# Edge blocks of a graph layer taken by pairs in the last program of a four-layer kernel

## The diff under test

Two blocks (a pair p = blocks 2p and 2p + 1) are now handled together. One call of `messages` weighs both, one `add_sum` adds both sums; each of their operations has twice the elements. The look-ups of both (18 matmuls) stand together, and so do the sums of both (18 matmuls). Quarters 1 and 3 weigh a pair and sum it on TensorE; quarters 2 and 4 add the pair's sums and make the one-hots of the next pair. On TensorE the look-ups stand between experts 2 and 3 and behind expert 6. `split`, `oh` and `oht` hold one pair. `messages` and `add_sum` are also called by an earlier program, as before, for one block.

```diff
@@ -1069,22 +1069,23 @@
 
 def messages(v, me, looked, got, look, split):
 
+    n = look.shape[1]
     high = high_halves(split)
     msg, left, last = (split[:, :, a, :] for a in range(PARTS))
-    me.link(v.tensor_reduce(look[:, :, :], looked.rearrange("p (c a h) -> p c h a", c=GC, a=PARTS), AX.X, ALU.add))
+    me.link(v.tensor_reduce(look[:, :, :], looked.rearrange("p (c a h) -> p c h a", c=n, a=PARTS), AX.X, ALU.add))
     me.link(v.tensor_tensor(look[:, :, :], look[:, :, :], got[:, :, HC + HEADS:TAB], ALU.mult))
     me.link(v.tensor_tensor(msg[:, :, HC:ROW], look[:, :, :], got[:, :, HC:HC + HEADS], ALU.max))
     me.link(v.tensor_tensor(msg[:, :, 0:HC].rearrange("p c (h f) -> p c h f", f=CH),
                             got[:, :, 0:HC].rearrange("p c (h f) -> p c h f", f=CH),
-                            over(msg[:, :, HC:ROW].unsqueeze(3), [P, GC, HEADS, CH]), ALU.mult))
+                            over(msg[:, :, HC:ROW].unsqueeze(3), [P, n, HEADS, CH]), ALU.mult))
     me.link(v.tensor_tensor(left, msg, high[:, :, 0, :], ALU.subtract))
     return v.tensor_tensor(last, left, high[:, :, 1, :], ALU.subtract)
 
 
 def add_sum(v, me, summed, added, here):
-    me.link(v.tensor_reduce(added[:, :], summed.rearrange("p (a f) -> p f a", a=PARTS), AX.X, ALU.add))
-    here = here.rearrange("p a f -> p (a f)")
-    return v.tensor_tensor(here, here, added[:, :], ALU.add)
+    n = here.shape[1]
+    me.link(v.tensor_reduce(added[:, 0:n, :], summed.rearrange("p (u a f) -> p u f a", u=n, a=PARTS), AX.X, ALU.add))
+    return v.tensor_tensor(here, here, added[:, 0:n, :], ALU.add)
 
 
 def edge_tables(nc, w, sorted_src, sorted_dst, rest_keys, rest_sums, rest_far, tables, table, keep):
...
@@ -1482,6 +1483,8 @@
     N = TB * P
     LOOK = PARTS * HEADS
     SUM = PARTS * ROW
+    SUMS = 2 * GC * LOOK
+    PAIRS = tiles // 2
     QUAD = 2
     AHEAD = 8
     QT = QUAD * TB
...
@@ -1513,9 +1516,9 @@
         node_col = s.sb("node_col", [P, P, GC], BF16)
         oh = s.sb("oh", [P, 2, P, GC], BF16)
         oht = s.sb("oht", [P, 2, GROUP], BF16)
-        look = s.sb("look", [P, GC, HEADS])
-        split = s.sb("split", [P, 2, GC, PARTS, ROW])
-        added = s.sb("added", [P, ROW])
+        look = s.sb("look", [P, 2 * GC, HEADS])
+        split = s.sb("split", [P, 2 * GC, PARTS, ROW])
+        added = s.sb("added", [P, 2, ROW])
         b_gat = s.sb("b_gat", [P, HC])
         gamma = s.sb("gamma", [P, HC])
         beta = s.sb("beta", [P, HC])
...
@@ -1648,7 +1651,7 @@
             def window(b):
                 at = sp.value_load(first[0:1, 0, b:b + 1], min_val=0, max_val=n_edges)
                 if b > 1:
-                    sp.wait_ge(oh_ready, b - 1)
+                    sp.wait_ge(oh_ready, b // 2)
                 sp.dma_start(wide[:, b % 2, :], sorted_dst[bass.ds(at, GROUP), :]
                              .rearrange("n o -> o n").broadcast_to([P, GROUP])).then_inc(wide_in[b % 2], 16)
...
@@ -1743,7 +1746,7 @@
             for b in range(tiles):
                 if b >= RING:
 
-                    pool.wait_ge(msg_ready, b - RING + 1)
+                    pool.wait_ge(msg_ready, (b - RING) // 2 + 1)
                 pool.wait_ge(rows_in[b % AHEAD], 32 * (b // AHEAD) + 32)
 
                 n = E1 * ((b - RING - 2) // 4 - QUAD - 2) + 2 * ((b - RING - 2) % 4)
...
@@ -1764,25 +1767,28 @@
         def _(pe):
             pe.wait_ge(consts, 9)
 
-            def look_up(b):
-                pe.wait_ge(oh_ready, b + 1)
-                for c in range(GC):
-                    mm = pe.matmul(b_att[b % 2][:, LOOK * c:LOOK * c + LOOK],
-                                   oht[:, b % 2, :].rearrange("p (n c) -> p c n", c=GC)[:, c, :],
-                                   far_parts[:, b, :, :].rearrange("p a h -> p (a h)"), start=True, stop=True)
+            def look_up(p):
+                if not 0 <= p < PAIRS:
+                    return
+                pe.wait_ge(oh_ready, p + 1)
+                for u in range(2):
+                    for c in range(GC):
+                        at = LOOK * (GC * u + c)
+                        mm = pe.matmul(b_att[p % 2][:, at:at + LOOK],
+                                       oht[:, u, :].rearrange("p (n c) -> p c n", c=GC)[:, c, :],
+                                       far_parts[:, 2 * p + u, :, :].rearrange("p a h -> p (a h)"), start=True, stop=True)
                 mm.then_inc(look_done, 1)
 
-            def attend(b):
-                if has_block(b):
-                    pe.wait_ge(msg_ready, b + 1)
+            def attend(p):
+                if not 0 <= p < PAIRS:
+                    return
+                pe.wait_ge(msg_ready, p + 1)
+                for u in range(2):
                     for c in range(GC):
-                        mm = pe.matmul(b_att[b % 2][:, GC * LOOK:GC * LOOK + SUM], oh[:, b % 2, :, c],
-                                       high_halves(split[:, b % 2, :, :, :])[:, c, :, :]
-                                       .rearrange("p a f -> p (a f)"),
+                        mm = pe.matmul(b_att[p % 2][:, SUMS + SUM * u:SUMS + SUM * u + SUM], oh[:, u, :, c],
+                                       high_halves(split[:, :, :, :])[:, GC * u + c, :, :].rearrange("p a f -> p (a f)"),
                                        start=(c == 0), stop=(c == GC - 1))
-                    mm.then_inc(sum_done, 1)
-                if b >= 0 and has_block(b + 1):
-                    look_up(b + 1)
+                mm.then_inc(sum_done, 1)
 
             def up(g, e):
                 n = g * E1 + e
...
@@ -1896,21 +1902,19 @@
                                    start=True, stop=True)
                 mm.then_inc(logit_done, 1)
 
-            look_up(0)
             for i in range(-1, LAST):
-                b, m, t, f = 4 * i + 2, i - QUAD, i - QUAD - 1, i - QUAD - 2
+                p, m, t, f = 2 * i + 1, i - QUAD, i - QUAD - 1, i - QUAD - 2
                 if i == QUAD:
                     pe.wait_ge(weights, 208)
                 apply_att(t)
                 turn_gates(0, m)
-                attend(b)
+                attend(p)
                 if i < 1:
                     for n in (0, 1):
                         count_rest(8 * i + 8 + n)
                 bias(0, m)
 
                 expert(f, 0)
-                attend(b + 1)
                 if i < 1:
                     for n in (2, 3):
                         count_rest(8 * i + 8 + n)
...
@@ -1918,8 +1922,9 @@
                 turn_gates(1, f)
 
                 expert(f, 2, lambda: turn_x2(t))
+                look_up(p + 1)
                 expert(f, 3, lambda: logits(t))
-                attend(b + 2)
+                attend(p + 1)
                 if i < 1:
                     for n in (4, 5):
                         count_rest(8 * i + 8 + n)
...
@@ -1930,7 +1935,7 @@
                 expert(f, 5)
                 project(m)
                 expert(f, 6)
-                attend(b + 3)
+                look_up(p + 2)
                 if i < 1:
                     for n in (6, 7):
                         count_rest(8 * i + 8 + n)
...
@@ -2076,25 +2081,36 @@
                                               over(base_no[:, k:m].unsqueeze(2), [P, m - k, GC]), ALU.subtract))
                 edge.wait()
 
-            def hots(b):
-                v.tensor_tensor(oh[:, b % 2, :, :], node_col[:, :, :], over(low[:, b, :].unsqueeze(1), [P, P, GC]),
-                                ALU.is_equal)
-                v.wait_ge(wide_in[b % 2], 16 * (b // 2) + 16)
-                v.tensor_scalar(oht[:, b % 2, :], wide[:, b % 2, :], node_no[:, b:b + 1], None, ALU.is_equal)\
-                    .then_inc(oh_ready, 1)
-
-            def attend(b):
-                if has_block(b):
-                    v.wait_ge(look_done, b + 1)
+            def hots(p):
+                if not 0 <= p < PAIRS:
+                    return
+                after(v, sum_done, p)
+                for u in range(2):
+                    b = 2 * p + u
+                    edge.mark(v.tensor_tensor(oh[:, u, :, :], node_col[:, :, :],
+                                              over(low[:, b, :].unsqueeze(1), [P, P, GC]), ALU.is_equal))
+                    v.wait_ge(wide_in[u], 16 * p + 16)
+                    ins = v.tensor_scalar(oht[:, u, :], wide[:, u, :], node_no[:, b:b + 1], None, ALU.is_equal)
+                    if u == 0:
+                        edge.mark(ins)
+                edge.wait()
+                ins.then_inc(oh_ready, 1)
+
+            def weigh_edges(p):
+                if not 0 <= p < PAIRS:
+                    return
+                v.wait_ge(look_done, p + 1)
+                for b in (2 * p, 2 * p + 1):
                     v.wait_ge(gathered[b % RING], (16 * GC) * (b // RING + 1))
-                    messages(v, edge, b_att[b % 2][:, 0:GC * LOOK], got[:, b % RING, :, :], look,
-                             split[:, b % 2, :, :, :]).then_inc(msg_ready, 1)
-                if has_block(b - 1):
```

(33 more changed lines are left out.)

## What the kernel has to compute

```python
x = x + gnn0(layernorm(x), adj)
x = x + ffn0(layernorm(x), edge_index)
x = x + gnn1(layernorm(x), adj)
x = x + ffn1(layernorm(x))        # 8 experts, 128 -> 256 -> 128, all of them, two with a weight

# ffn0: 4 heads of 4 channels
h = (x_flat @ W_gat).reshape(M, 4, 4)
e = leaky_relu(a_src[src] + a_dst[dst], 0.2)
ee = exp(e - segment_max(e, dst)[dst])
alpha = ee / (segment_sum(ee, dst)[dst] + 1e-16)
agg = segment_sum(h[src] * alpha[:, :, None], dst) + b_gat
scores = layernorm(agg).reshape(M, 4, 4).mean(1)
g = softmax(top2(scores))
out = sum(g[e] * (gelu(x @ W1[e] + b1[e]) @ W2[e] + b2[e]) for e in range(4))
```

## The kernel as it stood

| | before |
|---|---|
| median of 3 runs | 3262.24 us (3258.65 to 3263.87) |
| the profiled execution, its own time | 3254.32 us |
| its span | 3252.6 us |
| PE busy, whole span | 2508.0 us (77%) |
| DVE busy, whole span | 2500.0 us (77%) |
| ACT busy, whole span | 1730.7 us (53%) |
| POOL busy, whole span | 1165.2 us (36%) |
| PE busy, 2324 to 2532 us (208 us) | 176.99 us |
| DVE busy, same stretch | 172.40 us |
| ACT busy, same stretch | 123.41 us |
| granted TensorE clock, same stretch | 0.89 |

### Profiler output for the unedited kernel

The page is one execution under the profiler, slowest core; times in us unless marked ns, Lnnn a source line. Parts: engine busy times, 40 slices in busy tenths (PEclk is TensorE's granted clock), DMA queues, the critical chain, the costliest instruction groups (busy, mean ns, idle before and its releaser), DMA issues.

```text
span 3252.6 us, 48907 instructions
## 1 busy us (share of the span) xinstructions
PE 2508.0 (77%) x15405; PEld 1870.6 (58%) x15406; DVE 2500.0 (77%) x7322; ACT 1730.7 (53%) x3052; POOL 1165.2 (36%) x1205
## 2 busy tenths in 40 slices
PE   0788888888888884122588888888888888888889
PEld 0566666666666662122466666666666666666666
DVE  7878877877687864455788888888878888888764
ACT  0556656665665661022365656565656565656544
POOL 0000000000000000477777666666666666666100
PEclk7899999998998996555699998988888989899899
DMA  2011111111111102333333433333333333334200
GB/s 95 26 46 52 43 43 52 46 52 40 40 40 40 46 27 71 95 59 75 91 87 84 96 72 90 78 89 72 93 74 88 78 76 91 89 78 95 56 14 11
DMA packets 228555, 210.48 MB, mean 65 GB/s; under 512 B 70780, under 2 KB 160584, under 8 KB 227656
## 3 DMA queue, kind: packets, MB, share of 16 engines
q1 hardware_dynamic: 190008, 190.83, 19.8%
q0 software_dynamic: 37280, 14.38, 5.5%
q10 hardware_dynamic: 1008, 2.15, 0.2%
HBM read 159.49 MB, written 47.74 MB: 64 GB/s over the span
## 4 chain that ended last, share of the span: by engine, by line
PE 24%; DVE 23%; POOL 6%; issue 5%; DVEq 0%; ACT 0%; DMA 0%; POOLq 0%
PE lay_b_y L1803 11%; PE lay_b_z L1794 9%; DVE keep_x L2178 6%; POOL lay_got L1756 6%; DVE lay_xn L2213 2%; DVE lay_stats L2202 2%; PE lay_b_b L1845 1%; PE lay_b_att L1770 1%; DVE lay_oht L2083 1%; DVE lay_oh L2080 1%; PE lay_b_g L1895 1%; PE lay_b_att L1779 1%; PE lay_b_g L1863 1%; DVE lay_split L1080 1%; DVE keep_x L2251 1%
## 5 line engine op out<-in xcount | busy, mean ns | idle before, releaser
L1756 POOL DMA_INDIRECT lay_got<-node_table,lay_idx x1152 | 1140.7, 990 | 534.1 <-issue 313.8
L1803 PEld LDWEIGHTS lay_b_y<-lay_w,lay_hid 128*128 128x128 f32 x4096 | 533.7, 205 | 159.9 <-issue 127.6
L1803 PE MATMUL lay_b_y<-lay_w,lay_hid 128*128 128x128 f32 x4096 | 541.2, 289 | 45.5 <-DVE keep_x L2178 45.4
L1948 ACT ACTIVATE lay_hid<-lay_b_z,lay_b 128x512 f32<-128x512 f32 x512 | 338.4, 683 | 430.1 <-PE lay_b_z L1794 429.4
L1794 PE MATMUL lay_b_z<-lay_xin,lay_w 128*128 128x512 f32 x1024 | 559.7, 674 | 5.2 <-ACT lay_hid L1948 5.2
L886 POOL MEMSET find_no_src<- 128x9 int32 x1 | 0.1, 107 | 1243.4 <-POOLq L48 1243.4
L2178 DVE SCALAR_TENSOR_TENSOR keep_x<-lay_b_y,lay_gates,keep_x 128x128 f32<-128x128 f32 x1024 | 287.5, 343 | 191.2 <-PE lay_b_y L1803 171.4
L2026 ACT ACTIVATE lay_unused<-lay_hub_wide,lay_halves 128x1152 bf16<-128x1152 uint16 x256 | 320.0, 1250 | 108.1 <-DMA lay_hub_wide<-sorted_dst 103.9
L468 PE MATMUL front_b_h<-front_xt,front_m 128*128 128x512 f32 x512 | 274.0, 667 | 59.5 <-ACT front_act_m L578 30.9
L1794 PEld LDWEIGHTS lay_b_z<-lay_xin,lay_w 128*128 128x128 f32 x1024 | 197.5, 214 | 161.8 <-issue 149.0
L224 DVE TENSOR_TENSOR sort_keys<-sort_keys 128x1024 f32<-128x1024 f32 (+2 forms) x182 | 257.5, 1415 | 42.3 <-ACT sort_keys L546 39.8
(11 more groups left out here) (396 smaller groups left out, 4231.5 us busy)
## 6 DMA issues: line engine op xcount, KB each, us to landing
lay_wide<-sorted_dst SPq DMA_DIRECT2D x128, 288.0 KB
lay_hub_wide<-sorted_dst SPq DMA_DIRECT2D x128, 288.0 KB, 3.6
made<-front_y SPq DMA_DIRECT2D x128, 256.0 KB, 2.0
lay_y<-made SPq DMA_DIRECT2D x32, 1024.0 KB
lay_got<-node_table,lay_idx POOLq DMA_INDIRECT x1152
front_adj<-in_adj SPq DMA_DIRECT2D x32, 256.0 KB, 3.0
keep_x<-in_x SPq DMA_DIRECT2D x32, 256.0 KB, 3.4
lay_adj<-in_adj SPq DMA_DIRECT2D x32, 256.0 KB, 4.8
```

The costliest lines, as they stand in the source:

```text
L1756: pool.indirect_dma_start(out=got[:, b % RING, c, :], out_offset=None, in_=table, in_offset=bass.IndirectOffsetOnAxis(ap=idx[:, b % AHEAD, ...
L1803: mm = pe.matmul(b_y[n % 2][:, P * j:P * j + P], hid[n % 2][:, c, P * j:P * j + P], w2[:, e * HK + c, :], start=(c == 0), stop=(c == HK - 1))
L1948: act.activation(hid[n % 2][:, c, :], b_z[c][:, :], ACT.Gelu, bias=b1[:, e * HK + c:e * HK + c + 1]).then_inc(hid_ready, 1)
```

## Measured

The edit cost 1.1% of the run time.

| | before | after |
|---|---|---|
| median | 3260.44 us (6 runs) | 3295.27 us (3289.63 to 3303.47, 6 runs) |
| ratio to before | | 1.0107, 95% interval 1.0091 to 1.0123 |
| profiled execution, own time | 3254.32 us | 3289.01 us |
| its span | 3252.6 us | 3287.3 us |

The change made the kernel 1.1% slower, 35 us. The page of the kernel after, part 1: busy time, share of the span and instructions of each engine.

A forecast was written before the change was run, and what follows sets the result against it. Bound within each step: VectorE in the first two quarters, TensorE's chain from the third. 28 steps at -0.4 us give -11, the first steps some -3: 3262 - 14 = 3248 us, 8 in 10 between 3222 and 3275.

The forecast's parts named there:

- VectorE's saving: First half of a step, where VectorE is the bound: eight operations a pair instead of sixteen, 1.5 us less on the path.
- 18 look-ups on TensorE's path: Second half of a step, between experts 2 and 3: 18 more matmuls on TensorE's part of the path, 1.0 us.
- the sum: The forecast's total per step of four blocks: -1.5 + 1.0 + 0.1 = -0.4 us, giving -11 us over 28 steps.
- The clock: Before expert 2: fewer interruptions only lengthen TensorE's wait, its matmuls already slow at 3.46 us; 0.1 us a step.
- The rival that was named: TensorE at the low clock longer after its longer wait: 1.3 us more per step, +36 us, 3284 us; slower given 0.22.
- The second half's saving: Second half of a step, where VectorE has slack: 1.5 us saved there too, but worth about nothing on the path.
- The start: The first steps, without experts: some 3 us faster in all.

## Looking back

### Why the prediction was wrong

Forecast was 3248 us, 14 us faster; measured were 3295.27 us, 35 us slower. VectorE's saving came as forecast, 1.4 us a step where VectorE is the bound. It was outweighed by three costs of the new order, 2.7 us a step together: 18 look-ups on TensorE's path (1.1 us, foreseen), expert 2's matmuls at the low clock in all steps instead of half of them (0.9 us, forecast at 0.1), and a load that comes too late for a pair (0.66 us, not in the sum at all). The main cause of the slowdown is the first two: the change put TensorE's work where TensorE was the bound and took it from where it was not. Both lie between the third layer's statistics (`lay_stats`) and TensorE's logit matmuls (`lay_gw`), a stretch that grew from 12.65 to 14.66 us a step.

- **Eighteen look-ups on TensorE's path: forecast 1.0 us a step, measured 1.1 us.** With TensorE's idle time filled with unused matmuls in both kernels, so that expert 2 runs at the same clock, statistics to logits take 12.29 us in the changed kernel and 11.19 us before. With the look-ups moved into the idle time before the norms are turned, the changed kernel gave back 36 us (ratio to the kernel before 0.9997 for 1.0107). This term was right in kind and nearly in size.
- **The clock: this is the step that failed.** The prediction said that fewer interruptions in the first half only lengthen TensorE's wait before expert 2, whose matmuls "already" took 3.46 us, and gave it 0.1 us a step. That was read from one step. In the kernel before, 12 of 26 steps had these matmuls at 2.0 us, at 2.4 GHz; only 14 had them at 1.2 GHz. Before them TensorE idles twice, ahead of the turning of the norms and behind it: 1.17 and 1.52 us on average in the kernel before, 3.04 and 1.24 us in the changed one, since sums and look-ups no longer break up the first half (in one step of the kernel before, from 2468.02 us on, they held TensorE for 2.1 us between experts 0 and 1) and TensorE reaches the first wait earlier. There all 26 steps had the low clock. Filling the first idle time shortened statistics to logits by 2.37 us a step in the changed kernel and by 1.46 us in the kernel before: the change added 0.9 us. The Trainium skill's page "TensorE: Matmul & The Clock Gate", section "Part 1: The HAM clock gate (the "warmup" mystery)", has it that "the default state is throttled, and activity releases the throttle". These runs agree: 18 matmuls with an unused result took the granted clock of 1700 to 3000 us from 0.86 to 0.94, expert 2 to 2.02 us in all steps and the time to 0.9943 of the kernel before.
- **The rival that was named came true.** It was TensorE at the low clock for longer after its longer wait, 1.3 us a step and 3284 us. The mechanism was that; it cost 0.9 us, and other losses made up the rest.
- **VectorE's saving: forecast 1.5 us a step on the path, and it is there.** From the start of the first weighing to the third layer's first product (`lay_hp`) a step takes 3.75 us instead of 4.56, and all that lies outside `lay_hp` to logits is 0.87 us shorter. In the quarter with the sums and one-hots, another 0.55 us are saved, seen only once the late load is removed (11.28 us for 11.83 from `lay_hp` to the statistics). Together 1.4 us. The second half's saving counts for next to nothing, as forecast: 0.87 less 0.81 leaves 0.06 us.
- **A load that the prediction did not look at: the second thing that failed.** A pair needs the target window of its second block a quarter earlier, and SyncE issues it behind a load that waits for ScalarE's counting. VectorE waited for it 13.4 us in 17 waits; with both windows of a pair issued together `lay_hp` to statistics took 0.66 us less, and the ratio was 1.0072 for 1.0107, some 11 us (the two intervals just touch).
- **The start: forecast 3 us of gain, and it lost 9.** From the program's first one-hot to the third `lay_hp` it took 293.9 us before and 303.0 us after. VectorE now waits for the gathered rows of two blocks instead of one: until the third `lay_hp` it waited for them 93.9 us, at most 15.8 at once, against 80.3 us and at most 9.9. All five kernels with pairs that were traced show it (300.5 to 306.9 us, 93.7 to 95.5 us of these waits) and neither of the two without (293.2 and 293.9 us, 79.7 and 80.3); no run changes it alone. (The last program begins near 1,341 us, not near 1,500 as its description says.)

By place in the step, the differences between the two kernels are -0.87 - 0.55 + 0.66 + 1.1 + 0.9 = +1.24 us, which is the measured 55.42 - 54.18. This is how the measured difference divides and no independent check of it, since the last two numbers divide one stretch by the runs with the idle time filled. Over the 26 steps between the third and the 29th `lay_hp` the two traces differ by 33.9 us. Ahead of them lie +2.9 us (9.2 lost, less 6.3 by which the program itself began earlier, in a part that was not changed), behind them -2.2 us.

That the three losses are distinct was shown by removing them together: with the look-ups moved, nine unused matmuls behind them and the windows issued by twos the kernel took 3185.2 us beside 3252.32 us (0.9793), 102 us below the changed kernel, where the single edits gave 36, 53 and 11. Part of that gain the kernel before can have too: with its own idle time filled it ran at 0.9881. The pairing itself is worth 0.9% then, so it was not what made the kernel slower; its place in TensorE's and SyncE's order was.

What stays open: why, before, idle times of the same lengths (1.4 and 1.5 us) were followed by the full clock in one step and the low one in the next. In the 5 steps in which TensorE did not idle ahead of the turning of the norms the clock was always full; in the 21 in which it idled 1.4 to 1.7 us there it was low in 14 and full in 7.

### What to carry to other kernels

When work is bundled, lay out on each engine where the bundle ends up against the stretch in which that engine is the bound: 18 look-ups cost 1.1 us a step behind TensorE's wait and nothing ahead of it. Read the clock at such a place over all steps, not one: a group that shows two durations in its instances is a loss that a longer idle time can make permanent. And a load that was early enough for a block may be late for a pair, when it stands in an ordered queue behind a load that waits for another engine.

### What was not expected of the hardware

Eighteen matmuls with an unused result in a 3.6 us idle time of TensorE made the changed kernel 53 us faster, and nine made the kernel before 1.2% faster (3216.17 beside 3257.71 us): expert 2's same eight matmuls took 2.02 us behind them and up to 3.76 us without. Idle time cut to about 2.0 and 1.3 us by moving the look-ups did not help, expert 2 stayed low in all 26 steps. With the first idle time closed, a second one of 0.8 to 1.1 us on average was harmless: in neither kernel was one of 27 steps low.
